# A mixture-of-experts and sparse-attention block with its normalisation, slot tables, shared expert and distance 64 rearranged

## Chip, cores and metric

The kernel runs on one core of one Trainium2 chip, in one launch. The metric is the device time in microseconds (us). Three runs of the kernel before took 621.63, 626.57 and 630.26 us, so its median is 626.57 us. Beside them stands one execution with the profiler on, which took 616.96 us; its span (first to last instruction) is 615.2 us.

## What is computed

Eight sequences of 512 tokens with 256 features go through a layer norm, then through two branches whose product is added to the input: an attention in which each token sees only the tokens at distances 0, 1, 2, 4, ..., 256 behind it, and a mixture of seven routed experts (two for each token) with one shared expert.

```python
xn = layernorm(x)                                  # x: (8, 512, 256), all float32
qkv = xn @ W_qkv + b_qkv                           # 16 heads of 16
attn = where(fenwick_mask(T), q @ k.T * Dh**-0.5, -inf)   # key s of query t: t-s in {0, 1, 2, 4, ..., 256}
s = softmax(attn) @ v @ W_proj + b_proj
sh = gelu(xn @ sw1 + sb1) @ sw2 + sb2              # shared expert
logits = xn @ gate_w.T + expert_bias               # 7 routed experts
topv, topi = top_k(logits, 2); w = softmax(topv)
routed = sum over the two chosen e of w_e * (gelu(xn @ rw1[e] + rb1[e]) @ rw2[e] + rb2[e])
out = x + s * silu(sh + routed)
```

## The kernel before

The host only reshapes; one core does all. A batch (one sequence) is 128 partitions by 4 token groups by 256 features. Every engine runs its own program; all five are written out from one list of stages, PLAN (function `plan`, with `attention`, `pv`, `shared`, `combines`, `tile_stages` and `weave`), so that the place of a stage in that list is its place on each engine that takes part in it. Engines meet only in semaphores. Loads, stores and copies between partitions are issued by SP, in the order of the list; an issue that waits holds everything behind it on SP. GpSimd (POOL) issues the gathers and scatters.

The stages, in the order in which they run:

- **Keys.** `stat(b)`: VectorE (DVE) takes mean and variance (L784, L787); POOL makes the inverse deviation (L540, L542). `norm(b)`: DVE multiplies two small columns (L792) and ScalarE (ACT) scales the four groups in place (L578). `txn`: TensorE (PE) transposes them (L937), ACT moves them to `xnt` (L583). `xnput`: SP stores the normalised rows to DRAM (L463), and behind the last of them loads the projection and the seven experts' weights (L465, L467). `k(b, t)`: PE makes keys and routing logits (L913, L915); ACT puts the keys in the place of the normalised rows (L592, L593). `q` makes queries in a PSUM tile of their own, `q_ps` (L920, L924).
- **Attention of a batch** has ten distances. For the first three (0, 128, 256; `WHOLE = 3`) the partner token lies in the same partition, so DVE multiplies queries by keys in place (`smul`, L828) and sums heads (`sred`, L833). For the seven others SP first copies the keys, shifted by the distance across partitions, into one of `KS = 4` buffers (`kshift`, L455 and L457). `sm1`, `sm2` are the softmax (DVE L839 to L858, ACT L625). `pv` multiplies values by probabilities (L883) in the same way, with values shifted into `VS = 4` buffers (`vshift`); the sums into `acc` are DVE's for the first three distances (L890) and POOL's for the seven others (L561). `attention(b)` holds the scores of batch b together with the values of batch b-1.
- **Routing.** `route` on DVE ranks the logits (L707 to L743), `rcount` on PE counts (L943 to L945), `rexp` on ACT makes the weights. Eight `inv` stages turn the token-to-slot map round: DVE writes two one-hot tables (L803, L806), POOL one product (L547), ACT eight scaled copies (L601), PE 16 matmuls (L952). The tables have two buffers each, and between two `inv` stages the list puts one other stage (values, queries or a piece of the shared expert). `tiles`, `found` finish the lists of rows to read and to write.
- **Shared expert** of a batch: `shup` (L985, ACT L615) and `shdn` (L924, ACT L621), stored to DRAM (L495). Batches 0 to 2 lie around the routing, 3, 4 and 5 in the attention of batches 1 and 2, 6 and 7 in that of batch 7 (`SHARED_AT`).
- **Tiles.** 70 tiles of 128 tokens of one expert each (`TILES_AT` spreads them over the attention of batches 1 to 6): POOL gathers the rows (L531), PE transposes (`tx`), multiplies (`up`), transposes (`th`), multiplies (`dn`) with ACT between (L637, L641, L645, L651), POOL scatters the result to DRAM (`yput`, L565). There are `XR = 8` buffers for gathered rows and `YR = 4` for results; ACT may write a result buffer again only when its scatter has landed.
- **Ends.** `gload(b)`: SP loads routed and shared rows (L508, L509), first when every scatter has landed; `gsum`: PE adds them (L1030 to L1032) and ACT takes the silu (L657); `comb`: DVE multiplies by the projected attention and adds the input (L896, L898); `store`: SP writes the result (L513) when `comb` is done. `ENDS_AT` puts three batches into the attention of batch 7 and the rest behind.

The list around the routing reads:

```python
    s += shared(0) + [("route",), ("rcount",), ("rexp",)] + shared(1)
    between = [("v", 0, 0), ("v", 0, 1), ("q", 1, 0), ("q", 1, 1), ("shup", 2, 0), ("shup", 2, 1), ("shdn", 2, 0), ("shdn", 2, 1)]
    for c in range(NCOL // INV):
        s += [("inv", c), between[c]]
```

## Time and profile before

| | |
|---|---|
| median of three runs | 626.57 us (621.63 to 630.26) |
| the profiled execution's own time | 616.96 us |
| its span | 615.2 us |
| busy: PE, PEld | 474.0 us (77%), 366.5 us (60%) |
| busy: DVE, POOL, ACT | 384.9 us (63%), 301.9 us (49%), 249.0 us (40%) |
| mean granted TensorE clock | 0.913 of full speed |
| DMA | 116.13 MB, mean 189 GB/s |

Busy shares are means over stages with different limits; the rows further below are taken stage by stage. Times in the rows are microseconds from the start of the span. In the timeline, a row gives the start, the length, the engine, the line, the operation, output and inputs, the count, and in brackets the engine's idle time before it with what ended that. A row with x4 merges four neighbours. PEld is the weight load of PE. SPq is SP's queue of DMA issues; an issue's length there includes what it waited for.

### The profile page before, as it was taken

Reading aid. Unit: us, or ns where it says so; the run is one execution under the profiler, and the core shown is the slowest. Engines: PE = TensorE matmul, PEld = TensorE weight load, DVE = VectorE, ACT = ScalarE, POOL = GpSimd, SP = SyncE. Lnnn points to the kernel's source line nnn. Section 1 sums busy time; section 2 is a strip of 40 time slices with the busy share of each in tenths; the row PEclk is TensorE's granted clock in tenths of the full one; section 3 lists DMA queues with packets and bytes.
Section 4 is the critical chain, followed back from the end, with each engine's and each line's share of the span. In section 5 each row is a group of like instructions: output and inputs, shape, how many; then the busy total and the mean of one; then the engine's idle time right before and its main releaser. Section 6 shows DMA issues by size and latency. Waiting matters only on the chain.

```text
span 615.2 us, 7248 instructions
## 1 busy us (share of the span) xinstructions
PE 474.0 (77%) x2138; PEld 366.5 (60%) x2138; DVE 384.9 (63%) x471; ACT 249.0 (40%) x588; POOL 301.9 (49%) x227
## 2 busy tenths in 40 slices
PE   0867781768697999896899799979998691839555
PEld 0756651556565777785778688868887450425223
DVE  6580018533389798789579559764958954573532
ACT  2565540243353544453355345535555162222111
POOL 2400000212055877886888888888887232133310
PEclk9998896898898999899899889979999797869878
DMA  9551495000086958976994995898599639299572
GB/s 303 192 173 69 150 277 171 34 2 0 19 218 176 259 168 233 247 205 180 272 260 141 257 246 159 229 261 220 148 258 238 253 92 310 75 311 258 165 254 69
DMA packets 48351, 116.13 MB, mean 189 GB/s; under 512 B 7543, under 2 KB 24184, under 8 KB 47291
## 3 DMA queue, kind: packets, MB, share of 16 engines
q1 hardware_dynamic: 41595, 98.10, 55.6%
q0 software_dynamic: 6720, 17.58, 10.5%
q8 instruction: 20, 0.33, 0.2%
q14 instruction: 16, 0.13, 0.1%
HBM read 35.95 MB, written 21.76 MB: 94 GB/s over the span
## 4 chain that ended last, share of the span: by engine, by line
PE 35%; DMA 19%; issue 10%; POOL 10%; DVE 10%; ACT 9%; SPq 6%; DVEq 0%; POOLq 0%; ACTq 0%
DMA routed<-ys,writes 9%; PE bank_d L915 9%; PE bank_d L924 5%; DMA w_e<-shared 5%; POOL acc L561 5%; PE q_ps L924 3%; PE prb_ps L952 3%; POOL xs L531 3%; SPq L455 3%; DMA vslots<-v 3%; POOL routed L565 2%; PE bank_d L1030 2%; ACT rows L578 2%; PE bank_d L1031 2%; PE bank_d L985 2%
## 5 line engine op out<-in xcount | busy, mean ns | idle before, releaser
L561 POOL TENSOR_TENSOR acc<-acc,vslots 128x1024 f32<-128x1024 f32 x56 | 134.2, 2396 | 96.6 <-DVE vslots L883 95.3
L915 PE MATMUL bank_d<-w_e,tile_f 128*128 x560 | 152.3, 397 | 0.0
L883 DVE TENSOR_TENSOR vslots<-vslots,prb_ps 128x1024 f32<-128x1024 f32 x56 | 67.9, 1216 | 83.4 <-DMA vslots<-v 83.4
L915 PEld LDWEIGHTS bank_d<-w_e,tile_f 128*128 128x128 f32 x560 | 101.4, 200 | 10.0 <-issue 0.5
L828 DVE TENSOR_TENSOR kslot<-q_ps,kslot 128x1024 f32<-128x1024 f32 x56 | 68.1, 1216 | 45.9 <-DMA kslot<-rows 45.9
L531 POOL DMA_INDIRECT xs<-normalised,reads x70 | 74.1, 1058 | 31.3 <-DVE slot_w L769 14.9
L565 POOL DMA_INDIRECT routed<-ys,writes x70 | 72.4, 1034 | 22.9 <-issue 16.7
L913 PE MATMUL bank_d<-brow,tile_row 128*128 128x256 f32 x140 | 55.8, 399 | 22.1 <-ACT tile_f L645 19.6
L651 ACT ACTIVATE ys<-bank_d,slot_w 128x256 f32<-128x256 f32 x70 | 33.2, 474 | 90.9 <-DMA routed<-ys,writes 64.0
L547 POOL TENSOR_TENSOR vslots<-vslots,cst 128x560 f32<-128x560 f32 x8 | 10.2, 1280 | 120.2 <-DVE vslots L806 120.2
L833 DVE TENSOR_REDUCE sco<-kslot 128x64 f32<-128x1024 f32 x56 | 67.2, 1210 | 0.0
L1030 PE MATMUL bank_d<-w_e,cst 128*128 128x512 f32 x32 | 20.8, 736 | 39.6 <-DMA w_e<-shared 39.6
L913 PEld LDWEIGHTS bank_d<-brow,tile_row 128*128 128x128 f32 x140 | 27.6, 197 | 27.7 <-ACT tile_f L645 23.4
L657 ACT ACTIVATE w_e<-bank_d 128x512 f32<-128x512 f32 x16 | 9.6, 597 | 69.1 <-PE bank_d L1032 69.1
L641 ACT ACTIVATE tile_f<-bank_d 128x256 f32<-128x256 f32 x70 | 26.9, 384 | 24.3 <-PE bank_d L915 24.2
L915 PE MATMUL bank_d<-wqkv,xnt 128*128 128x264 f32 x128 | 36.2, 416 | 0.0
L937 PE MATMUL bank_d<-cst,rows 128*128 128x128 f32 x64 | 10.8, 324 | 31.0 <-ACT rows L578 31.0
L1030 PEld LDWEIGHTS bank_d<-w_e,cst 128*128 128x128 f32 x32 | 6.6, 229 | 45.6 <-issue 45.5
L952 PE MATMUL prb_ps<-vslots,xs 128*128 128x140 f32 x128 | 21.0, 328 | 16.5 <-ACT vslots L601 16.5
L952 PEld LDWEIGHTS prb_ps<-vslots,xs 128*128 128x128 f32 x128 | 19.8, 229 | 19.7 <-issue 19.6
L924 PE MATMUL bank_d<-wp,mixt 128*128 128x256 f32 x128 | 31.3, 389 | 0.0
L985 PE MATMUL bank_d<-xnt,w_e 128*128 128x512 f32 x64 | 31.2, 624 | 0.0
(133 smaller groups left out, 894.7 us busy)
## 6 DMA issues: line engine op xcount, KB each, us to landing
kslot<-rows SPq DMA_DIRECT2D x24, 448.0 KB
vslots<-v SPq DMA_DIRECT2D x24, 448.0 KB
rows<-in_x SPq DMA_DIRECT2D x16, 512.0 KB, 8.4
w_e<-routed SPq DMA_DIRECT2D x8, 1024.0 KB, 7.1
normalised<-rows SPq DMA_DIRECT2D x8, 512.0 KB, 3.3
kslot<-rows SPq DMA_DIRECT2D x16, 256.0 KB
shared<-shb SPq DMA_DIRECT2D x16, 256.0 KB, 2.8
vslots<-v SPq DMA_DIRECT2D x16, 256.0 KB
```

Source lines behind the costliest of these rows:

```text
L531: pool.indirect_dma_start(xs[:, m % XR, :], None, xn_dram, bass.IndirectOffsetOnAxis(ap=reads[:, m:m + 1], axis=0), bounds_check=NT * P - ...
L561: pool.tensor_tensor(dst, dst, src, ALU.add).then_inc(pv_added, 1)
L565: pool.indirect_dma_start(routed_dram, bass.IndirectOffsetOnAxis(ap=writes[:, m:m + 1], axis=0), ys[:, m % YR, :], None, bounds_check=2 * ...
L828: dve.tensor_tensor(score_product(b, i), q_ps[:, lo:TC], src, ALU.mult).then_inc(smul_done, 1)
L833: dve.tensor_reduce(sco[:, first:TH, COLUMN[i]], score_product(b, i).rearrange("p (h n) -> p h n", n=DH), AX.X, ALU.add)\
L883: dve.tensor_tensor(dst.rearrange("p (h n) -> p h n", n=DH), src.rearrange("p (h n) -> p h n", n=DH), p, ALU.mult).then_inc(pv_done, 1)
L913: pe.matmul(o, pick, bias, start=True, stop=False)
L915: mm = pe.matmul(o, left(c), right(c), start=False, stop=c == CH - 1)
L924: mm = pe.matmul(dst[:, n * C:(n + 1) * C], left(n, c), right(c), start=False, stop=n == 1 and c == CH - 1)
L952: mm = pe.matmul(prb_ps[:, 0:2 * RT], by_place[c % 2][:, n, :], found[c % 2][:, n, :], start=c + n == 0, stop=c * INV + n == NCOL - 1)
L985: mm = pe.matmul(dst[:], w1_e[:, SHARED, c, i * P:(i + 1) * P], xnt[:, b, c * T:(c + 1) * T], start=c == 0, stop=c == CH - 1)
L1030: pe.matmul(o, ident, y[:, 2 * j:2 * j + 2, 0, :], start=True, stop=False)
```

## The change

1. The normalisation moves from ACT to DVE: one DVE instruction for each group (subtract the mean, multiply by the inverse deviation), no small column any more. The bias tables come one batch later in the list, and the store of normalised rows stands ahead of the transposes.
2. The first four shifted key copies stand behind all eight stores of normalised rows on SP, ahead of the attention of batch 0. The load of the projection and the experts moves behind the shared expert of batch 1 (`weights`).
3. The slot tables have three buffers (the third uses `acc0`), and the eight `inv` stages follow one another; values and queries come behind.
4. The shared expert of batches 2 to 7 stands in the attention of batch 1, ahead of its tiles (`SHARED_AT`, where `TILES_AT` now puts 3 tiles); its buffers are now those of the tiles (`tile_f`, `ys`), so the first two tiles wait for its last stores.
5. `YR = 8` result buffers, `VS = 5` value buffers.
6. Distance 64 is the fourth of `WHOLE`: no copies; DVE multiplies each half of the partitions by the other half's keys or values (two instructions for one), and DVE, not POOL, adds it.
7. In the ends the store of batch b-2 stands ahead of `comb(b-1)` in the list, so that SP has the next load in front of the store.

```diff
-DIST = [0, 128, 256, 1, 2, 4, 8, 16, 32, 64]
+DIST = [0, 128, 256, 64, 1, 2, 4, 8, 16, 32]
+HALF = 3
-WHOLE = 3
+WHOLE = 4
-VS = 4
+VS = 5
-YR = 4
+YR = 8
-TILES_AT = {1: 5, 2: 11, 3: 13, 4: 14, 5: 14, 6: 13}
+TILES_AT = {1: 3, 2: 13, 3: 14, 4: 14, 5: 13, 6: 13}
-SHARED_AT = {1: (3, 4), 2: (5,), 7: (6, 7)}
+SHARED_AT = {1: (2, 3, 4, 5, 6, 7)}
...
-        out += [("comb", b - 1), ("store", b - 1)] if b else []
+        out += [("store", b - 2)] if b >= 2 else []
+        out += [("comb", b - 1)] if b else []
         out += [("gload", b - 1 + GS)] if b and b - 1 + GS < B else []
-    return out
+    return out + [("store", B - 1)]
...
-        s += [("tables",)] if b == 0 else []
+        s += [("tables",)] if b == 1 else []
-            s += [("norm", b - 1), ("txn", b - 1, 0), ("txn", b - 1, 1), ("xnput", b - 1)]
+            s += [("norm", b - 1), ("xnput", b - 1), ("txn", b - 1, 0), ("txn", b - 1, 1)]
...
-            s += [("q", 0, t) for t in range(TT // 2)] + [("kshift", 0, WHOLE + i) for i in range(KS)]
+            s += [("q", 0, t) for t in range(TT // 2)]
         if b == B:
-            s += attention(0)
-    s += shared(0) + [("route",), ("rcount",), ("rexp",)] + shared(1)
-    between = [...]
-    for c in range(NCOL // INV):
-        s += [("inv", c), between[c]]
+            s += [("kshift", 0, WHOLE + i) for i in range(KS)] + attention(0)
+    s += shared(0) + [("route",), ("rcount",), ("rexp",)] + shared(1) + [("weights",)]
+    s += [("inv", c) for c in range(NCOL // INV)] + [("v", 0, 0), ("v", 0, 1), ("q", 1, 0), ("q", 1, 1)]
...
-        hs = sb("hs", [P, CH, T])
-        shb = [sb(f"shb{i}", [P, 2 * C])[:] for i in range(2)]
+        hs = tile_f[:, 0:2].rearrange("p a b n -> p a (b n)")
+        shb = [tile_f[:, 2].rearrange("p b n -> p (b n)"), ys[:, 0:2].rearrange("p b n -> p (b n)")]
...
-                    for t in range(b * TT, (b + 1) * TT):
-                        act.activation(rows[:, 1 + t, :], rows[:, 1 + t, :], ACT.Identity, bias=rstd[:, 2, t:t + 1],
-                                       scale=rstd[:, 1, t:t + 1]).then_inc(norm_done, 1)
...
+                    for t in range(b * TT, (b + 1) * TT):
+                        dve.tensor_scalar(rows[:, 1 + t, :], rows[:, 1 + t, :], mv[:, t, 0:1], rstd[:, 1, t:t + 1],
+                                          ALU.subtract, ALU.mult).then_inc(norm_done, 1)
...
-                    if c >= 2:
-                        dve.wait_ge(inv_done, c - 1)
+                    if c >= 3:
+                        dve.wait_ge(inv_done, c - 2)
...
+                    if m < 2:
+                        act.wait_ge(sh_out[0], 16 * B)
                     act.activation(hr_t[:, m % 2], src[:, 0:C], ACT.Copy).then_inc(free, 1)
...
+            def halves(a):
+                h = P // 2
+                return (slice(h, P), flat(a[0:h, 1:TT + 1, :])), (slice(0, h), flat(a[h:P, 0:TT, :]))
...
+                    if i == HALF:
+                        to = score_product(b, i)
+                        for into, source in halves(rows[:, b * TT:b * TT + TT + 1, :]):
+                            ins = dve.tensor_tensor(to[into, :], q_ps[into, :], source, ALU.mult)
+                        ins.then_inc(smul_done, 1)
```

The first place is SP at the start, from the stores of normalised rows (`normalised<-rows`) to the shifted key copies (`kslot<-rows`). Before:

```order
L463 DMA normalised<-rows 128x1024 x2
L455 DMA kslot<-rows 112x1024
...
L457 DMA kslot<-rows 8x1024
L463 DMA normalised<-rows 128x1024 x6
L465 DMA wp<-in_w_proj 128x2x256
L467 DMA w_e<-in_w 128x14x256 x2
L455 DMA kslot<-rows 112x1024
```

Now, on SP at the same place:

```order
L466 DMA normalised<-rows 128x1024 x8
L458 DMA kslot<-rows 112x1024
...
L498 DMA shared<-ys 128x512
L468 DMA wp<-in_w_proj 128x2x256
L470 DMA w_e<-in_w 128x14x256 x2
L458 DMA vslots<-v 112x1024
```

All key copies now stand behind the eight stores and ahead of the weights, which stand behind the first shared rows.

The second place is PE around the slot tables (`prb_ps<-vslots,xs`) and the shared expert (`bank_d<-xnt,w_e` is `shup`, `q_ps` are queries). Before:

```order
L952 MATMUL prb_ps<-vslots,xs 128x140 x8
L920 MATMUL q_ps<-brow,qkv_pick 128x512
L924 MATMUL q_ps<-wqkv,xnt 128x256 x4
L952 MATMUL prb_ps<-vslots,xs 128x140 x8
L985 MATMUL bank_d<-xnt,w_e 128x512 x2
```

Now, on PE at the same place:

```order
L970 MATMUL prb_ps<-vslots,xs 128x140 x16
L970 MATMUL prb_ps<-vslots,acc 128x140 x8
...
L938 MATMUL q_ps<-brow,qkv_pick 128x512
L942 MATMUL q_ps<-wqkv,xnt 128x256 x4
...
L1003 MATMUL bank_d<-xnt,w_e 128x512 x4
...
L1033 TENSOR_LOAD tile_ei
```

Nothing stands between the tables any more; behind the queries and values six whole shared batches follow, then the first tile, and only then the queries of batch 2.

The third place is SP in the ends: `w_e<-routed` is `gload`, `out_x<-w_e` is `store`. Before:

```order
L513 DMA out_x<-w_e 128x4x256 [waits o_made]
L455 DMA vslots<-v 112x1024 [waits pv_added,d_free2,d_free4]
L457 DMA vslots<-v 16x1024
L508 DMA w_e<-routed 128x2048 [waits d_free1,d_free4]
L509 DMA w_e<-shared 128x1024
```

Now, on SP at the same place:

```order
L511 DMA w_e<-routed 128x2048 [waits d_free2,d_free1]
L512 DMA w_e<-shared 128x1024
L458 DMA vslots<-v 96x1024 [waits pv_added,d_free0,d_free2]
L460 DMA vslots<-v 32x1024
L458 DMA vslots<-v 112x1024 [waits pv_added,d_free3,d_free0]
L458 DMA vslots<-v 15x1024
L460 DMA vslots<-v 1x16x64
L516 DMA out_x<-w_e 128x4x256 [waits o_made]
```

The third load (the first that follows a `gsum`) stood behind the first store; now it stands ahead of it.

## Rows read from the trace of the kernel before

**Rows 1.** Stretches: busy us (instructions) of each engine, granted clock, DMA share, GB/s
```profile
218.20:474.70 256.50, 235.58 (x1208) 198.28 (x1208) 196.34 (x197) 120.88 (x299) 211.75 (x159) 0.95 0.83 219
474.70:615.20 140.50, 89.61 (x254) 49.80 (x252) 74.06 (x68) 36.80 (x53) 37.28 (x17) 0.83 0.63 199
...
540.00:575.00 35.00, 23.51 (x63) 13.11 (x64) 15.57 (x17) 6.44 (x10) 9.85 (x5) 0.79 0.93 282
```

**Rows 2.** Timeline of DVE, the start of each phase
```profile
90.13 1.22 DVE L828 TENSOR_TENSOR kslot<-q_ps,kslot 128x1024 f32<-128x1024 f32 x1 [45.92 <-DMA kslot<-rows]
...
98.04 0.38 DVE L707 TENSOR_TENSOR lg<-lg,ebias 128x224 f32<-128x224 f32 x1
...
111.77 1.23 DVE L803 TENSOR_TENSOR xs<-cst,slot_f 128x1024 f32<-128x1024 f32 x1
...
167.80 0.23 DVE L763 TENSOR_SCALAR mixt<-prb_ps 128x70 f32<-128x70 f32 x1 [9.15 <-PE prb_ps L952]
...
174.69 1.22 DVE L828 TENSOR_TENSOR prod_a<-q_ps,rows 128x1024 f32<-128x1024 f32 x1
...
218.21 1.21 DVE L828 TENSOR_TENSOR prod_a<-q_ps,rows 128x1024 f32<-128x1024 f32 x1
...
474.67 1.21 DVE L828 TENSOR_TENSOR prod_a<-q_ps,rows 128x1024 f32<-128x1024 f32 x1
```

**Rows 3.** Timeline of SP's queue, first key copies and the stores behind them
```profile
27.68 1.60 SPq L455 DMA_DIRECT2D kslot<-rows  x2
...
36.12 34.92 SPq L463 DMA_DIRECT2D normalised<-rows  x6
```

**Rows 4.** Timeline of ACT: a normalisation, the last keys, first scaled tables
```profile
60.94 2.07 ACT L578 ACTIVATE rows<-rows,rstd 128x256 f32<-128x256 f32 x4
...
80.70 0.38 ACT L592 ACTIVATE rows<-bank_d 128x256 f32<-128x256 f32 x1 [0.56 <-PE bank_d L915]
...
81.71 0.38 ACT L592 ACTIVATE rows<-bank_d 128x256 f32<-128x256 f32 x1 [0.56 <-PE bank_d L915]
...
117.18 2.04 ACT L601 ACTIVATE vslots<-vslots,weight 128x70 f32<-128x70 f32 x8
```

**Rows 5.** Timeline of PE: transposes, slot tables, shared expert
```profile
63.15 1.07 PE L937 MATMUL bank_d<-cst,rows 128*128 128x128 f32 x8 [2.58 <-ACT rows L578]
...
119.37 3.78 PE L952 MATMUL prb_ps<-vslots,xs 128*128 128x140 f32 x16 [2.72 <-ACT vslots L601]
...
165.62 2.15 PE L952 MATMUL prb_ps<-vslots,xs 128*128 128x140 f32 x16 [2.72 <-ACT vslots L601]
...
173.48 3.60 PE L985 MATMUL bank_d<-xnt,w_e 128*128 128x512 f32 x8
...
181.94 3.60 PE L985 MATMUL bank_d<-xnt,w_e 128*128 128x512 f32 x8
```

**Rows 6.** Groups of DVE instructions, whole span: busy us, mean ns of one
```profile
L784 DVE BATCH_NORM_STATS2 stats<-rows 128x6 f32<-128x256 f32 x32 | 11.2, 411 | 4.1 <-DMA rows<-in_x 4.1
...
L855 DVE TENSOR_TENSOR prb_ps<-ex,red 128x512 f32<-128x512 f32 x8 | 10.3, 1287 | 0.3
...
L890 DVE TENSOR_TENSOR acc<-acc,part 128x768 f32<-128x768 f32 x8 | 7.7, 958 | 0.3
...
L679 DVE TENSOR_SCALAR kslot<-cst 128x128 f32<-128x128 f32 x1 | 0.3, 268 | 0.0
```

**Rows 7.** Timeline of POOL amid the tiles
```profile
336.31 2.38 POOL L561 TENSOR_TENSOR acc<-acc,vslots 128x1024 f32<-128x1024 f32 x1
338.84 1.03 POOL L531 DMA_INDIRECT xs<-normalised,reads  x1 [0.16 <-POOL acc L561]
340.18 1.01 POOL L565 DMA_INDIRECT routed<-ys,writes  x1 [0.31 <-issue]
```

**Rows 8.** Waits, whole span: us in total, times, longest
```profile
ACT ys L651 <- DMA routed<-ys,writes: 64.0, 27, 6.4
...
SPq L513 <- DVE w_e L898: 51.1, 6, 13.7
```

More of the change, by code:

```diff
@@ L243, in plan @@
         if n:
-            early = ends.index(("store", n - 1)) + 1
+            early = ends.index(("comb", n - 1)) + 1
             early, ends = ends[:early], ends[early:]
@@ L315, in build @@
         vslots = sb("vslots", [P, VS, TC])
-        prod = [sb("prod_a", [P, TC]), sb("prod_b", [P, (TT - 1) * C])]
-        part = sb("part", [P, (TT - 1) * C])
+        prod = [sb("prod_a", [P, TC]), sb("prod_b", [P, TC])]
+        part = sb("part", [P, TC])
         acc = [sb(f"acc{i}", [P, TT, C]) for i in range(2)]
@@ L463, in _ @@
                     sp.dma_start(xn_b[b], rows[:, 1 + b * TT:1 + (b + 1) * TT, :]).then_inc(xn_out[b], 16)
-                    if b == B - 1:
-                        sp.dma_start(wp[:], w_proj.rearrange("(c p) n -> p c n", p=P)).then_inc(wp_in, 16)
-                        for raw, dst in ((w1, w1_e), (w2, w2_e)):
-                            sp.dma_start(dst[:, 0:E], raw[0:E].rearrange("e (c p) n -> p e c n", p=P)).then_inc(experts_in, 16)
+                if kind == "weights":
+                    sp.dma_start(wp[:], w_proj.rearrange("(c p) n -> p c n", p=P)).then_inc(wp_in, 16)
+                    for raw, dst in ((w1, w1_e), (w2, w2_e)):
+                        sp.dma_start(dst[:, 0:E], raw[0:E].rearrange("e (c p) n -> p e c n", p=P)).then_inc(experts_in, 16)
                 if kind == "kshift":
@@ L555, in _ @@
                     b, i = a
-                    lo = DIST[i] if i < WHOLE else 0
+                    lo = DIST[i] if i < WHOLE and i != HALF else 0
                     pool.wait_ge(pv_done, b * ND + i + 1)
@@ L882, in _ @@
                         src = dst = vslots[:, n % VS, :]
-                    dve.tensor_tensor(dst.rearrange("p (h n) -> p h n", n=DH), src.rearrange("p (h n) -> p h n", n=DH),
-                                      p, ALU.mult).then_inc(pv_done, 1)
+                    if i == HALF:
+                        for into, source in halves(vbuf[b % 2][:]):
+                            ins = dve.tensor_tensor(dst[into, :].rearrange("p (h n) -> p h n", n=DH),
+                                                    source.rearrange("p (h n) -> p h n", n=DH), p[into], ALU.mult)
+                        ins.then_inc(pv_done, 1)
+                    else:
+                        dve.tensor_tensor(dst.rearrange("p (h n) -> p h n", n=DH), src.rearrange("p (h n) -> p h n", n=DH),
+                                          p, ALU.mult).then_inc(pv_done, 1)
                     if dve_adds(b, i) and i:
-                        lo = DIST[i] if i < WHOLE else 0
+                        lo = DIST[i] if i < WHOLE and i != HALF else 0
                         dve.wait_ge(pv_done, b * ND + i + 1)
```

50 lines of the change are left out of this document (24 added, 26 removed).

## Prediction, made before the changed kernel was run

> **What bounds the kernel now.** I read the stretches first [rows 1], then each engine's timeline at the ends of the phases [rows 2 to 5, 7], last the sums of waits [rows 8]. The reader is to see four phases with four different limits.
>
> *Keys, to 98.0 us.* DVE stands still for 45.92 us before the product at 90.13 [rows 2]: it needs the fifth shifted key copy. SP has that copy behind six stores of normalised rows, which hold it from 36.12 to 71.0 [rows 3], and behind the weights. The stores wait for the normalisation on ACT, which takes 2.07 us a batch [rows 4] in a loop: ACT normalises batch b+1 only when it has emptied the keys of an earlier batch, and PE then idles 2.58 us for it [rows 5]. The last keys leave PE's banks at 82.1 [rows 4], yet routing starts at 98.04 [rows 2].
>
> *Routing and tables, to 174.7.* From 98.04 to 111.77 DVE ranks; then eight tables take from PE's first at 119.37 to its last at 165.62 [rows 5], 6.6 us apart, as two buffers and the stages put between make DVE, ACT and PE take turns. The lists are begun at 167.80 and attention of batch 1 at 174.69 [rows 2].
>
> *Tiles, to 474.7.* From batch 2 (218.21) to batch 7 (474.67) [rows 2] POOL is busy 211.75 of 256.5 us, yet it is the limit, because each gather or scatter costs it more than its own length: 338.84 to 340.18 is 1.34, and an add takes 2.53 with the start behind it (336.31 to 338.84), some 2.27 where a scatter precedes it without a gap [rows 7]. POOL's 159 instructions there are 35 adds and 124 transfers: 35 x 2.27 + 124 x 1.33 = 244 us, 95% of the stretch. PE is busy 235.58, DVE 196.34 [rows 1]. ACT's 64.0 us of waits for scatters [rows 8] follow from POOL issuing them late.
>
> *Ends, 140.5 us.* No engine is busy over 64% and the clock is 0.83 [rows 1]. SP waits 51.1 us in all for results to store [rows 8], with the next load and value copies behind it.
>
> **The change part by part**, as points in time of the profiled execution.
>
> *Keys.* DVE gets 32 normalisations of 256 elements. A TENSOR_SCALAR of half the width took 0.27 [rows 6]; ACT's own took 2.07/4 = 0.52. These are the bounds; I take 0.4, between them since nothing of this shape is shown. With the statistics (11.2/8 = 1.4 a batch [rows 6], and some 0.4 for their aggregation) a batch is 3.4 us, so the eighth is done at about 37 (at 0.52: 41). PE then no longer waits: a batch is four groups 1.01 apart (80.70 to 81.71, where ACT waits for PE [rows 4]) plus some 0.85 of transposes (1.07 less what overlaps [rows 5]), 4.9 us. It starts at about 19.5 (an estimate: two normalisations after the start of the first near 13.6, and their transposes): 19.5 + 8 x 4.05 + 6 x 0.85 + queries 3.9 + 1.5 for a slow start = 62.5. The 3.9 is what a shared batch takes behind its first matmuls, 8.46 - 3.60 with a gap of about 1 [rows 5], for those are the same matmuls as a batch of queries or values. SP issues the key copies from 37; the first four took 8.4 us to issue (27.68 to 36.12 [rows 3]), and DVE, with its four in-place distances first (about 8 us of cover, at the prices below), ends batch 0 near 60. So routing starts at 63, for 98.04: **-35 us**. At 0.52 DVE ends at 65, which costs 2.
>
> *Waits added there.* The normalisation waits for POOL's deviation; behind it stand the next statistics, and one batch lies between, so nothing is late. The weights move some 10 us later on SP (to 81); their first use is the first tile, at 164, so 80 us cover them.
>
> *Tables.* Ranking keeps its 13.7 us; 1 us is added since ACT now makes the weights right behind the first shared batch. DVE starts the tables at 78, but ACT is busy with the shared expert of batch 1 until 81, so its first table is at 81 for 117.18 [rows 4]. One turn of DVE (about 2), ACT 2.04 and PE 2.15 with three hand-overs is 6.9 us; three buffers make that 2.3 each. 81 + 2.4 + 8 x 2.3 = 101.5 for 167.80 [rows 2], so **-31 us** more. If PE takes the 3.78 of its first table [rows 5] each time, it is 13 later. Values, queries (8 us on PE) and the softmax follow: attention of batch 1 starts at 110 for 174.69, -65 in sum.
>
> *Shared expert.* One batch takes 8.46 us (173.48 to 181.94, rows 5), and six now stand in front of the queries of batch 2: 109.5 + values 3.9 + 6 x 8.46 + 3 for the first tile + 3.9 = 171. DVE's own work there (43 us, below) ends near 157 and then waits. Before, batch 2 began at 218.21: the lead shrinks to 47, **+17 us**. The first two tiles wait for the last shared store, with other tiles' moves behind them on ACT; the store is issued as its bank is emptied, so I take that into the 3.
>
> *Distance 64.* POOL loses an add a batch, DVE gains one add and two half-partition instructions (a multiply in scores, one in values), each at the price of a whole one. From 0.958 for 768 elements [rows 6] an add of 1024 is 1.2. The halves are not shown: between 0.6 (half the work) and 1.2 (length sets it); I take 1.2, as all rows here go by length. That is 3.6 us a batch, DVE 196/5 = 39 to 43, under POOL's 48 to 51: hidden. Were POOL's cover gone, it would cost 3.6 x 8 = 29.
>
> *Tiles.* Eleven gathers are out by then; 128 transfers and 30 adds remain: 128 x 1.33 + 30 x 2.27 = 238, and at the same 95% 249. So 171 + 249 = 420 for 474.67: **-8 us**. More result buffers alone I cost at nothing: the waits of ACT are POOL's lateness. Five value buffers, the same.
>
> *Ends.* The shared batches 6 and 7 are gone from them (four stores of 0.25 MB), and 1.5 MB of distance 64. 140.5 us at 199 GB/s were 28 MB [rows 1], 25.5 now. At the best rate, 282 GB/s [rows 1], that is 90; unchanged it is 140.5. In between, DVE has 74 + 5 us, and the last batch adds a chain behind the last values of mix, projection, sum and store, some 20 us. Going through SP's new order, a load is never behind the store of the batch before; each store is still waited for by the silu two batches later. I take 110: **-30 us**.
>
> Sum: -35 - 31 + 17 - 8 - 30, with 1 of rounding, 615.2 - 86 = 529.5 of span. The profiled execution's own time is 1.76 above its span, so 531; the median of runs stands 626.57 / 616.96 = 1.0156 above that: 540.
>
> *A rule against it.* DVE's L855, with both inputs in SBUF, has a mean of 1.29 us, more than the wider L890 with 0.958 [rows 6], by whose price for an element it would take 0.64: something holds it at times. The Trainium skill (SBUF — State Buffer, section "SBUF: two separate sides") says that a DVE instruction with two SBUF inputs and a GpSimd instruction that reads SBUF exclude each other for their whole length. The trace agrees as far as L855 goes. The new add for distance 64 is of that kind; L890 beside it, of that kind too, is not stretched [rows 6]. By the row the sum stays; by the rule it could rise as in the third rival.
>
> **The rivals.**
>
> 1. *The ends stay as they are.* They are a chain of load, sum, silu, product and store through two buffers, and SP's order was only one of its links. For it: DMA moves 282 GB/s in part of them, so loads will be slow anyway. Against it: 51.1 us of SP's waits. Then 420 + 140.5 + 1.76 = 562, times 1.0156: 571.
> 2. *More than I take.* POOL runs without gaps (238), the ends go at DMA's best rate plus a last store (95): 171 + 238 + 95 + 1.76 = 506, so 514. For it: eight result buffers let PE run ahead. Against: PE itself is busy over 90% of that stretch.
> 3. *DVE's new adds stand behind POOL's.* 8 adds by up to 2.4 us [rows 7], 19 us if all lie on the path: 559. Against: POOL's first add of a batch waits for DVE's last, so they seldom meet.
> 4. *Slower: TensorE at its lower clock through the tiles.* The change packs PE's work closer. One table took 3.78 us and a later one 2.15 [rows 5], 1.76 times, which I take for the two levels of the clock, 1.2 and 2.4 GHz; at the lower one PE's 235 us become 414, bound the tiles in POOL's place and add 165 to 249: 707. It decides once PE's work there is over 249 us, and outweighs the rest from 249 + 86 = 335, 1.43 times. Against: granted clock 0.95 with PE busy 92% of the stretch [rows 1].
>
> **How the numbers follow.** Forecast 0.53 (its own range 515 to 565), ends unchanged 0.24, more 0.13, adds 0.05, lower clock 0.03; 0.02 is left for gains that cancel within 2%, which is about what a measurement of this kernel can tell from no change. The range reaches to both neighbours and some beyond, 505 to 590. Faster by over 2%: 0.53 + 0.24 + 0.13 + 0.05 = 0.95; same 0.02; slower 0.03.
>
> **What would show it right or wrong.** DVE's first ranking at 60 to 68; tables on PE 2.2 to 2.6 us apart and the lists at 98 to 106; six shared batches 8.5 apart, queries of batch 2 at about 168; POOL without waits for DVE in batches 3 to 5, 49 to 53 us each; from attention of batch 7 to the end 100 to 120. Wrong would be keys still waiting for the normalisation, a clock near half in the tiles, or DVE waiting for value copies through all batches with POOL idle.

## The result and the profile after

The changed kernel takes 538.88 us (median of four runs, 536.85 to 543.92), the kernel before beside it 624.10 us; the ratio is 0.866, 95% interval 0.857 to 0.876. The profiled execution took 539.52 us with a span of 537.6 us. So 77.6 us of span are gone, and these are the points at which DVE begins each phase:

| begun by DVE | before | predicted | after |
|---|---|---|---|
| first ranking | 98.04 | 63 | 66.27 |
| lists | 167.80 | 101.5 | 107.35 |
| attention of batch 1 | 174.69 | 110 | 116.14 |
| attention of batch 2 | 218.21 | 171 | 176.82 |
| attention of batch 7 | 474.67 | 420 | 428.78 |
| end of the span | 615.2 | 530 | 537.6 |

The timeline of DVE after, the same places as [rows 2]:

```profile
66.27 0.39 DVE L708 TENSOR_TENSOR lg<-lg,ebias 128x224 f32<-128x224 f32 x1 [7.17 <-ACT lg L590]
...
107.35 0.22 DVE L764 TENSOR_SCALAR mixt<-prb_ps 128x70 f32<-128x70 f32 x1
...
116.14 1.22 DVE L840 TENSOR_TENSOR prod_a<-q_ps,rows 128x1024 f32<-128x1024 f32 x1
...
176.82 1.22 DVE L840 TENSOR_TENSOR prod_a<-q_ps,rows 128x1024 f32<-128x1024 f32 x1
...
428.78 1.22 DVE L840 TENSOR_TENSOR prod_a<-q_ps,rows 128x1024 f32<-128x1024 f32 x1
```

The 45.92 us that DVE stood still for a key copy [rows 2] are gone; it now waits 7.17 us for the last logits. The timeline of PE shows the tables and the start of two of the six shared batches, for [rows 5]:

```profile
99.69 2.15 PE L970 MATMUL prb_ps<-vslots,acc 128*128 128x140 f32 x16 [0.57 <-POOL vslots L550]
102.40 2.15 PE L970 MATMUL prb_ps<-vslots,xs 128*128 128x140 f32 x16 [0.57 <-POOL vslots L550]
105.12 2.15 PE L970 MATMUL prb_ps<-vslots,xs 128*128 128x140 f32 x16 [0.57 <-ACT vslots L598]
118.85 3.60 PE L1003 MATMUL bank_d<-xnt,w_e 128*128 128x512 f32 x8
127.32 3.60 PE L1003 MATMUL bank_d<-xnt,w_e 128*128 128x512 f32 x8
```

Tables are 2.72 us apart where they were 6.6; a shared batch takes 8.47. The stretches that answer to [rows 1], tiles and ends (busy us and instructions of PE, PEld, DVE, ACT, POOL, then granted clock, DMA share, GB/s):

```profile
176.82:428.78 251.96, 238.15 (x1280) 203.17 (x1281) 219.50 (x211) 131.85 (x322) 206.36 (x157) 0.99 0.74 198
428.78:537.60 108.82, 67.61 (x193) 36.54 (x191) 80.77 (x73) 22.10 (x35) 37.33 (x17) 0.83 0.77 238
```

DVE has grown from 196 to 220 us in the tiles, so that three engines now stand between 206 and 238 us of 252. Part of DVE's growth is not work: the same softmax product (L857, 128x640) takes 0.82 us in one batch and 3.49 in another, where an add of POOL lies on it. The timelines of DVE and POOL:

```profile
213.25 3.49 DVE L857 TENSOR_TENSOR ex<-sco,red 128x640 f32<-128x640 f32 x1
...
264.42 0.82 DVE L857 TENSOR_TENSOR ex<-sco,red 128x640 f32<-128x640 f32 x1
...
213.67 2.37 POOL L564 TENSOR_TENSOR acc<-acc,vslots 128x1024 f32<-128x1024 f32 x1
```

Its mean in the tiles is 2.28 us, where it was 0.83 before; its neighbours L851 and L867 are stretched in the same way, as L839 and L855 were before.

The profile also follows the work that ended last back, at each step to what released it; this is the chain. In the tiles it runs first along PE's instructions, from 289 us along POOL's, from 340 to 373 along DVE's, and then along all three and the value copies. Pieces of it at the turns (start, length):

```profile
286.19 0.12 PE bank_d L931
286.32 0.88 PE bank_d L933 x4
...
289.08 1.53 POOL routed L568
...
337.61 2.38 POOL acc L564
340.07 0.96 DVE acc L908
...
369.81 3.44 DVE ex L857
```

So no one engine sets the tiles. Of the waits over the whole span, those that answer to [rows 8] and the greatest of DVE:

```profile
PE bank_d L1048 <- DMA w_e<-shared: 32.9, 5, 14.6
...
DVE red L862 <- ACT ex L622: 30.7, 4, 14.2
...
DVE vslots L901 <- DMA vslots<-v: 20.0, 6, 5.4
...
DVE acc L908 <- POOL acc L564: 11.7, 3, 4.7
```

And of SP's own queue, over the whole span:

```profile
SPq L516 <- DVE w_e L916: 40.0, 7, 10.7
```

ACT's 64.0 us of waits for scatters are no longer among the waits above 6 us; SP still waits 40.0 us for results to store (51.1 before).

### The profile page after: what moved, and what is told of

Its sections match the earlier page's. It is cut to its first block, busy times and chain, and to the rows that moved or that the text cites. A ratio compares the mean times of both kernels' runs of the same rounds, so it can differ in the third digit from the quotient of the medians.

```text
span 537.6 us, 7211 instructions
## 1 busy us (share of the span) xinstructions
PE 451.2 (84%) x2138; PEld 353.4 (66%) x2138; DVE 433.4 (81%) x519; ACT 228.5 (42%) x550; POOL 295.1 (55%) x219
## 4 chain that ended last, share of the span: by engine, by line
PE 49%; DVE 19%; DMA 8%; POOL 8%; issue 7%; ACT 4%; SPq 4%; POOLq 0%; DVEq 0%; ACTq 0%
PE bank_d L933 16%; PE bank_d L942 11%; PE bank_d L1003 5%; DMA w_e<-shared 4%; DVE sco L845 3%; PE q_ps L942 3%; POOL acc L564 3%; PE bank_d L931 2%; POOL routed L568 2%; POOL xs L534 2%; DVE acc L908 2%; DVE kslot L840 2%; PE bank_d L938 2%; DMA xs<-normalised,reads 2%; SPq L458 2%
## 5 line engine op out<-in xcount | busy, mean ns | idle before, releaser
L564 POOL TENSOR_TENSOR acc<-acc,vslots 128x1024 f32<-128x1024 f32 x48 | 115.9, 2414 | 88.1 <-DVE vslots L901 86.7
L933 PE MATMUL bank_d<-w_e,tile_f 128*128 x560 | 145.5, 383 | 0.1
L901 DVE TENSOR_TENSOR vslots<-vslots,prb_ps 128x1024 f32<-128x1024 f32 x48 | 57.7, 1210 | 20.0 <-DMA vslots<-v 20.0
L840 DVE TENSOR_TENSOR kslot<-q_ps,kslot 128x1024 f32<-128x1024 f32 x48 | 58.3, 1215 | 1.5 <-DMA kslot<-rows 1.5
L931 PE MATMUL bank_d<-brow,tile_row 128*128 128x256 f32 x140 | 53.5, 382 | 5.8 <-ACT tile_f L644 4.8
L845 DVE TENSOR_REDUCE sco<-kslot 128x64 f32<-128x1024 f32 x48 | 57.4, 1209 | 0.0
L1048 PE MATMUL bank_d<-w_e,cst 128*128 128x512 f32 x32 | 19.6, 697 | 32.9 <-DMA w_e<-shared 32.9
L550 POOL TENSOR_TENSOR vslots<-vslots,cst 128x560 f32<-128x560 f32 x8 | 16.1, 2009 | 53.3 <-DVE vslots L812 53.3
L638 ACT ACTIVATE tile_f<-bank_d 128x256 f32<-128x256 f32 x70 | 26.8, 383 | 32.5 <-PE bank_d L933 32.5
L908 DVE TENSOR_TENSOR acc<-acc,part 128x768 f32<-128x768 f32 (+2 forms) x24 | 23.2, 968 | 12.4 <-POOL acc L564 11.7
L1039 PE MATMUL bank_d<-cst,xs 128*128 128x128 f32 x140 | 27.2, 276 | 6.0 <-DMA xs<-normalised,reads 6.0
L931 PEld LDWEIGHTS bank_d<-brow,tile_row 128*128 128x128 f32 x140 | 26.8, 191 | 8.1 <-ACT tile_f L644 5.9
L862 DVE TENSOR_REDUCE red<-ex 128x64 f32<-128x640 f32 x8 | 6.5, 815 | 30.7 <-ACT ex L622 30.7
L942 PE MATMUL q_ps<-wqkv,xnt 128*128 128x256 f32 x128 | 30.6, 382 | 0.0
```

The lines of the kernel that those rows point to most:

```text
L564: pool.tensor_tensor(dst, dst, src, ALU.add).then_inc(pv_added, 1)
L840: dve.tensor_tensor(score_product(b, i), q_ps[:, lo:TC], src, ALU.mult).then_inc(smul_done, 1)
L845: dve.tensor_reduce(sco[:, first:TH, COLUMN[i]], score_product(b, i).rearrange("p (h n) -> p h n", n=DH), AX.X, ALU.add)\
L901: dve.tensor_tensor(dst.rearrange("p (h n) -> p h n", n=DH), src.rearrange("p (h n) -> p h n", n=DH), p, ALU.mult).then_inc(pv_done, 1)
L908: dve.tensor_tensor(to, to, dst, ALU.add).then_inc(pv_added, 1)
L931: pe.matmul(o, pick, bias, start=True, stop=False)
```

## The experiments

Each kernel undoes, adds or leaves out one thing in the changed kernel, if nothing else is said. Phases are taken from DVE's first instructions as in the table above: "tiles" are batches 2 to 6, "ends" from attention of batch 7 to the end of the span. Ratios are to the kernel before on the same chip.

| kernel | first ranking | ranking to attention 1 | batch 1 | tiles | ends | run, us | ratio (95%) |
|---|---|---|---|---|---|---|---|
| changed kernel | 66.3 | 49.9 | 60.7 | 252.0 | 108.8 | 538.9 | 0.857 to 0.876 |
| norm_on_act | 98.4 | 51.5 | 60.7 | 253.5 | 108.4 | 574.7 | 0.917 to 0.933 |
| tables_in_turns | 64.8 | 58.2 | 57.9 | 253.0 | 106.7 | 546.4 | 0.872 to 0.886 |
| tables_two_buffers | 64.7 | 54.4 | 60.7 | 252.5 | 107.1 | 542.0 | 0.865 to 0.882 |
| distance64_copied | 65.0 | 49.9 | 61.5 | 253.0 | 112.2 | 544.2 | 0.864 to 0.881 |
| four_result_buffers | 65.6 | 49.9 | 60.7 | 269.6 | 109.7 | 553.7 | 0.883 to 0.893 |
| ends_order_back | 65.2 | 49.9 | 60.7 | 252.9 | 114.3 | 546.1 | 0.873 to 0.883 |
| shared_6_7_late | 64.1 | 49.8 | 46.2 | 253.1 | 114.0 | 529.3 | 0.844 to 0.854 |
| token_product_on_dve | 64.1 | 49.0 | 60.7 | 254.9 | 108.6 | 536.7 | 0.857 to 0.866 |
| no_expert_bias | 65.1 | 49.9 | 60.8 | 255.4 | 109.9 | 539.1 | 0.863 to 0.873 |
| small_pool_adds | 66.2 | 49.9 | 60.7 | 238.1 | 107.3 | 523.4 | 0.837 to 0.847 |
| three_end_buffers | 64.7 | 49.9 | 46.2 | 255.9 | 112.2 | 532.0 | 0.853 to 0.863 |
| late_shared_and_token | 64.4 | 49.1 | 46.2 | 252.2 | 112.8 | 527.2 | 0.844 to 0.852 |

Where two intervals overlap, the run alone does not part the two kernels; the phase can, since the phases that an edit does not touch repeat within about 2 us up to attention of batch 2, and tiles and ends within about 4. So the differences of 3 to 6 us in the ends that follow are little above this spread (106.7 to 109.9 in kernels that leave the ends alone).

### The keys: norm_on_act

```diff
-                        dve.tensor_scalar(rows[:, 1 + t, :], rows[:, 1 + t, :], mv[:, t, 0:1], rstd[:, 1, t:t + 1],
-                                          ALU.subtract, ALU.mult).then_inc(norm_done, 1)
+                    dve.scalar_tensor_tensor(rstd[:, 2, part_of], mv[:, part_of, 0], -1.0, rstd[:, 1, part_of],
+                                             ALU.mult, ALU.mult).then_inc(nb_done, 1)
...
+                        act.activation(rows[:, 1 + t, :], rows[:, 1 + t, :], ACT.Identity, bias=rstd[:, 2, t:t + 1],
+                                       scale=rstd[:, 1, t:t + 1]).then_inc(norm_done, 1)
```

> Edit: only the normalisation goes back to ACT (with DVE's small column ahead of it); all else as in the changed kernel, whose first ranking on DVE is at 66.27 us and whose profiled execution took 539.52. Theory (keys were bound by ACT's loop of normalisation and emptying of banks): the eighth normalisation is done near 70 again instead of 36.5, PE waits for ACT's rows some 2.6 us a batch, the first ranking is at 88 to 96, all later stages shift by as much, the run takes 560 to 570. Rival (the place of the key copies in SP's queue made the gain, not the engine of the normalisation): the ranking stays at 66 to 72 and the run at 539 to 545.

The ranking is at 98.44, where it was at 98.04 before the change: every microsecond of the gain in this phase goes back. That is more than expected (88 to 96), and so is the run, 574.7 us for 560 to 570. The waits up to 98.5 us show DVE without its key copies and PE without ACT's rows:

```profile
DVE kslot L846 <- DMA kslot<-rows: 41.8, 2, 41.3
PE bank_d L961 <- ACT rows L581: 32.9, 7, 17.3
```

The timeline of SP's queue, its stores of normalised rows:

```profile
17.20 60.17 SPq L466 DMA_DIRECT2D normalised<-rows  x8
```

The eight stores, which wait for the normalisation, end at 77.37 instead of 36.85, and the key copies stand behind them. SP's new order by itself, which this kernel keeps, gives nothing; the new engine with the old order was not tried.

### The tables: tables_in_turns, tables_two_buffers, token_product_on_dve

Two buffers (in both of the first two kernels), and in tables_in_turns also four stages between:

```diff
-                    if c >= 3:
-                        dve.wait_ge(inv_done, c - 2)
+                    if c >= 2:
+                        dve.wait_ge(inv_done, c - 1)
...
-    s += [("inv", c) for c in range(NCOL // INV)] + [("v", 0, 0), ("v", 0, 1), ("q", 1, 0), ("q", 1, 1)]
+    between = [("v", 0, 0), ("v", 0, 1), ("q", 1, 0), ("q", 1, 1)]
+    for c in range(NCOL // INV):
+        s += [("inv", c)] + between[c:c + 1]
```

> Edit: two buffers for the slot tables, and the four stages of values and queries between the first four tables, as before; the six shared batches stay where the change put them. Changed kernel: eight tables some 2.75 us apart, lists begun at 107.35, attention of batch 1 at 116.14. Theory (DVE, ACT and PE take turns, and what stands between them adds to the turn): the first two tables 6 to 7 us apart, the next two some 4.2, the rest 3.5, lists at 118 to 122; values and queries are then done, so attention of batch 1 is at 120 to 128, and the run takes 543 to 551. DVE's second table (L812) is back at 0.73 us if POOL beside it is what makes it 1.66. Rival (the pieces of the shared expert between them made the slow tables): tables 2.8 to 3.5 apart, attention of batch 1 at 112 to 117, run 535 to 541.

> Edit: two buffers instead of three for the slot tables, order as in the changed kernel. Theory (a turn of DVE, ACT and PE is 6.9 us with its hand-overs, two buffers make it 3.5 for each table where three gave 2.75): lists at 112 to 114 for 107.35, run 543 to 547. Rival (DVE's own two tables, 2.75 a pair, set the pace, so the third buffer does nothing): lists within 1 us of 107.35 and the run at 538 to 541.

With both back, lists come at 119.11 and attention of batch 1 at 122.98, inside what the theory gave; the run is 7.5 us slower (theory 543 to 551). With two buffers alone the ranking-to-lists time is 110.26 - 64.68 = 45.58 us against 41.08: the third buffer is worth 4.5 us, close to the theory, and the lists at 110.26 are short of the expected 112 to 114 mainly because this ranking came 1.6 us earlier. The run, 541.95, lies between the two forecasts. The timeline of DVE and POOL in tables_in_turns holds a table made alone and one made beside POOL:

```profile
82.10 2.04 POOL L552 TENSOR_TENSOR vslots<-vslots,cst 128x560 f32<-128x560 f32 x1 [47.16 <-DVE vslots L814]
83.08 1.66 DVE L814 TENSOR_TENSOR vslots<-cst,slot_f 128x560 f32<-128x560 f32 x1
...
96.41 0.73 DVE L814 TENSOR_TENSOR vslots<-cst,slot_f 128x560 f32<-128x560 f32 x1
97.22 1.12 POOL L552 TENSOR_TENSOR vslots<-vslots,cst 128x560 f32<-128x560 f32 x1 [5.70 <-DVE vslots L814]
```

Apart, they take 0.73 and 1.12 us; side by side 1.66 and 2.04, each longer by some 0.92. The third kernel takes POOL away:

```diff
-                    pool.tensor_tensor(found[c % 3][:, :, 0:RT], by_tile[c % 3],
+                    dve.wait_ge(places_made, c + 1)
+                    dve.tensor_tensor(found[c % 3][:, :, 0:RT], by_tile[c % 3],
```

> Edit: the product of the slot tables with the token numbers goes from POOL (2.0 us beside DVE's second table) to DVE, so POOL does nothing while the tables are made. Theory (DVE's second table, 1.66 us for 560 elements where it was 0.73 before, is held by POOL's product beside it): it falls back to 0.7 to 0.8, the product takes 0.7 to 0.8 on DVE, tables 2.7 to 2.9 us apart, lists at 107 to 109, run 538 to 541. Rival (it is long for another reason, such as ACT's copies or where its third buffer lies): it stays near 1.66, tables 3.4 to 4.2 apart, lists at 112 to 118, run 543 to 550.

Its groups of DVE, from 64 to 113 us:

```profile
L810 DVE TENSOR_TENSOR vslots<-vslots,cst 128x560 f32<-128x560 f32 x8 | 5.9, 743 | 0.3
L806 DVE TENSOR_TENSOR vslots<-cst,slot_f 128x560 f32<-128x560 f32 x8 | 5.9, 734 | 0.0
```

The table is back at 734 ns (mean 1542 in the changed kernel) and the product costs 743, so that the pace stays: tables 2.57 us apart, ranking to lists 40.83. The theory holds: POOL beside it is what stretched it. The lists, at 104.89, come earlier than forecast, of which 2.2 us are this ranking's. The run, 536.74, is not parted from 538.88.

### The tiles: four_result_buffers, distance64_copied, no_expert_bias, small_pool_adds

```diff
-YR = 8
+YR = 4
```

> Edit: YR = 4 instead of 8, nothing else. Theory (ACT's 64 us of waits for scatters were POOL's lateness, so that more buffers are worth nothing): ACT waits for scatters again, 30 to 60 us in all, and the tiles stay at 250 to 256 us, run 538 to 543. Rival (PE runs ahead of POOL with eight buffers, and that is part of the gain): tiles 260 to 275 us, run 548 to 562.

Here my theory fell: the tiles take 269.63 us and the run 553.66, as the rival said. The stretch of its tiles:

```profile
176.12:445.75 269.63, 242.59 (x1263) 207.15 (x1264) 222.14 (x211) 127.11 (x317) 209.90 (x158) 0.95 0.70 191
```

Three of the waits in it:

```profile
ACT ys L652 <- DMA routed<-ys,writes: 52.2, 14, 7.0
...
DVE red L862 <- ACT ex L622: 34.2, 5, 7.9
...
POOL acc L564 <- DVE vslots L901: 20.2, 5, 8.6
```

The reader is to follow it downwards: ACT waits for a scatter, the exponential of the softmax stands behind that on ACT, DVE waits 34.2 us for it (2.0 in the changed kernel's tiles), and POOL, which does the scatters, 20.2 us for DVE's products (9.0). PE, too, waits 26.4 us for tiles that ACT writes (4.8 in the changed kernel); the way over DVE and the way over PE were not taken apart. In the chain of these tiles the landing of scatters has 14.2%, in that of the changed kernel's tiles nothing.

Distance 64 copied and added by POOL again:

```diff
-DIST = [0, 128, 256, 64, 1, 2, 4, 8, 16, 32]
-WHOLE = 4
+DIST = [0, 128, 256, 1, 2, 4, 8, 16, 32, 64]
+WHOLE = 3
```

> Edit: distance 64 as before: copied by SP, added by POOL; the five value buffers stay. Theory (POOL's instructions set the pace of the tiles): five adds more in batches 2 to 6 at 2.27 make 11 us there, some 2 to 4 more in the ends, 550 to 556. Rival (PE, busy 238 of 252 us of the tiles in the changed kernel, sets it, and DVE now stands close behind with 219): POOL's adds are hidden, DVE loses 3.6 us a batch, tiles 245 to 253 us, run 533 to 542.

The tiles take 253.00 us, 1.0 more and not 11; the ends 3.4 more, to which SP's copies and 1.5 MB return. The run, 544.2, lies between the two forecasts, and the tiles speak for the rival. Their stretch:

```profile
176.31:429.31 253.00, 236.42 (x1269) 200.77 (x1267) 204.28 (x197) 131.81 (x321) 215.77 (x158) 0.98 0.81 215
```

And POOL's wait for DVE in it:

```profile
POOL acc L564 <- DVE vslots L901: 1.3, 1, 1.3
```

POOL has 9.4 us more, DVE 15.2 less, and POOL's wait for DVE falls from 9.0 to 1.3 us. POOL's added work takes the place of its waits, and DVE waits longer for POOL's sums (22.8 us for 11.7). This left two candidates for the limit: PE, busy 94.5% of the tiles, or POOL after all. Two kernels that leave work out were to part them. The first leaves out the experts' biases:

```diff
-                    tokens(dst[:, 0:C], lambda c: xs_t[:, m % 2, c * P:(c + 1) * P],
+                    plain(dst[:, 0:C], lambda c: xs_t[:, m % 2, c * P:(c + 1) * P],
...
-                    tokens(dst[:, 0:C], lambda c: hr_t[:, m % 2, c * P:(c + 1) * P],
+                    plain(dst[:, 0:C], lambda c: hr_t[:, m % 2, c * P:(c + 1) * P],
```

> Edit: the two matmuls that add an expert's bias are left out of every tile (so the output lacks the experts' biases); ACT, DVE, POOL and every DMA do what they did. PE loses 2 x 0.38 us a tile, some 51 us of its 238 in batches 2 to 6. Theory (PE's own work sets the pace of the tiles, since five adds more on POOL moved them by 1 us only): the tiles shrink from 252 to 222 to 240 us, where DVE (219.5 busy) or POOL (206) comes next, and the run takes 510 to 528. Rival (POOL's gathers and scatters set it, as the prediction had it): tiles 249 to 255 us, run 535 to 541.

Nothing moves: tiles 255.4 us, run 539.11. The 139 bias matmuls that the changed kernel's trace has in its tiles, 53.1 us in their own row, are gone, and PE's busy time falls by 6 only, as the stretch of the tiles shows:

```profile
175.71:431.11 255.40, 232.39 (x1148) 192.83 (x1149) 223.32 (x212) 132.74 (x323) 209.69 (x158) 0.95 0.75 197
```

The granted clock is 0.95 for 0.99, which may cost PE some 9 us (an estimate, 0.04 of 232), far less than the 53. Nor was 53 what PE had to give: in the changed kernel's chain above, a bias matmul stands with 0.12 us (L931), not with the 0.38 of its row, since it overlaps its neighbours; 139 of them are some 17 us (an estimate), of which the clock may take back 9. And the chain of this kernel leaves PE early and then stays on POOL, to 391 us:

```profile
232.04 0.88 PE bank_d L938 x4
...
233.70 1.80 POOL xs L534
...
387.87 2.37 POOL acc L564
```

So PE alone does not set the tiles; POOL stands so close behind it that a lighter PE gains nothing. The second leaves out most of the sums over shifted distances:

```diff
-                    pool.tensor_tensor(dst, dst, src, ALU.add).then_inc(pv_added, 1)
+                    pool.tensor_tensor(dst[:, 0:16], dst[:, 0:16], src[:, 0:16], ALU.add).then_inc(pv_added, 1)
```

> Edit: POOL's six adds of a batch take 16 columns instead of 1024 (so most of the sum over the shifted distances is left out); every wait, copy, gather and scatter stays. POOL loses some 2.2 us an add, 66 us of its 206 busy in batches 2 to 6. Theory (POOL's instructions with their gaps, 206.4 busy and 28.6 between issues of the 252, set the pace, and the five adds of the copied distance 64 fell into its last waits): tiles 222 to 240 us, where DVE's 219.5 is next, run 510 to 528. Rival (no engine's work sets it, as leaving out PE's matmuls moved nothing; it is the round from value copy to product, add and next copy, or the tiles' own chain): 246 to 255 us, run 533 to 541.

The stretch of its tiles:

```profile
176.80:414.90 238.10, 234.67 (x1280) 202.25 (x1280) 207.22 (x212) 131.76 (x322) 140.53 (x160) 0.99 0.76 209
```

The tiles fall to 238.1 us, 13.9 less, and the run to 523.35, 15.5 less. So POOL's adds are on the path, as the theory has it, at its upper end: 65.8 us of POOL's work bring 13.9, then something else is the limit. It is PE: the chain of these tiles runs along PE's instructions from the start to 398 us, and PE's busy share is 98.6%. Two things went at once, however: DVE's busy time is 12.3 us less, because its softmax products are no longer stretched beside POOL's adds (L857 back at 0.82 us). How much of the 13.9 is POOL's own time and how much that stretching was not parted.

### The ends: ends_order_back, shared_6_7_late, three_end_buffers

```diff
-        out += [("store", b - 2)] if b >= 2 else []
-        out += [("comb", b - 1)] if b else []
+        out += [("comb", b - 1), ("store", b - 1)] if b else []
```

> Edit: in the ends each store stands right behind its sum in the list again, ahead of the next load. Changed kernel: from attention of batch 7 to the end 108.8 us, SP waits 40.0 us for results to store. Theory (SP's order was one link of the chain; my sum gave the ends 30 us without saying how much of it is the order): 10 to 25 us longer ends, 549 to 563, and SP waits 50 us or more. Rival (the ends became shorter because two shared batches and the copies of distance 64 left them): within 3 us, 537 to 543.

The ends grow by 5.5 us (114.31) and the run by 7.2, between the two forecasts. SP's waits in the ends:

```profile
SPq L514 <- DVE w_e L914: 53.8, 7, 11.0
```

They are 40.0 in the changed kernel: of 13.8 us more of SP's waits 5.5 reach the end.

```diff
-SHARED_AT = {1: (2, 3, 4, 5, 6, 7)}
+SHARED_AT = {1: (2, 3, 4, 5)}
...
+        if b == 7:
+            s += shared(6) + shared(7)
         main = attention(b)
```

> Edit: the shared expert of batches 6 and 7 stands behind the last tile, ahead of attention of batch 7, instead of in batch 1; the second buffer of the ends moves to the gathered rows' memory so that the shared weights stay. Theory (one shared batch costs 8.46 us where PE bounds the stage, as in batch 1, and PE is busy only 31 of the first 55 us of the ends): batch 1 is 16.9 us shorter, the ends grow by 5 to 12, run 527 to 535. Rival (the ends became shorter because these two left them): the ends grow by 17 to 30, run 539 to 552.

The theory holds, though batch 1 is shorter by 14.5 us and not by 16.9: batch 1 takes 46.21 us for 60.68 and the ends 113.96 for 108.82, so two shared batches cost 14.5 us in batch 1 and 5.1 in the ends. The run is 529.25 us, 9.6 less. The two stretches:

```profile
113.92:160.13 46.21, 41.73 (x160) 28.76 (x159) 41.33 (x44) 16.75 (x27) 20.65 (x13) 1.00 0.69 200
...
413.24:527.20 113.96, 85.32 (x247) 47.51 (x245) 80.87 (x73) 27.24 (x43) 37.33 (x17) 0.89 0.75 238
```

In batch 1, DVE's 41.33 us are now level with PE's 41.73. In the ends PE has 17.7 us more work and the clock is higher, 0.89 for 0.83.

A third buffer for the ends, on top of that:

```diff
-GS = 2
+GS = 3
```

> Edit: on top of shared_6_7_late (529.25 us, ends 113.96), three buffers instead of two for the batches of the ends; the third lies in the memory of the gathered rows and the results, free by then. Theory (the ends are a chain load, sum, silu, product through two buffers, in which PE still waited 18.6 us for loads): a load starts one batch earlier, ends 102 to 110, run 517 to 525. Rival (the loads are bound by what DMA moves, 238 GB/s there): ends 112 to 116, run 527 to 531.

112.17 us of ends, 1.8 less, and a run of 531.95, nothing gained: the rival's times. Its reason, a DMA that moves no more, is not shown: the mean is 234 GB/s, but three stretches of 18.7 us in these ends move 297 to 363. The third buffer did what it was for, as PE waits 10.5 us for loads (18.6 without it); in its place PE now waits 9.6 us for sums of POOL.

### Together: late_shared_and_token

It holds the two diffs of shared_6_7_late and token_product_on_dve.

> Edit: shared_6_7_late and token_product_on_dve in one kernel, the two edits that came out fastest. Theory (one shortens batch 1, the other the tables, by 0 to 2 us): run 526 to 530, the ends 112 to 116, routing to lists 40.5 to 41. Rival (the product's gain was the spread of runs alone): run 528 to 532, nothing below shared_6_7_late.

527.20 us, ratio 0.848 (0.844 to 0.852): 11.7 us below the changed kernel, and the fastest that computes everything. From shared_6_7_late it is not parted (2.0 us, inside the intervals).

## Why the prediction was right, and where its steps were not

540 was forecast and 538.88 measured. That they meet within 1.1 us is partly luck: the sum gave 531 for the profiled execution, which took 539.52, and the 1.0156 by which I put the median above it came out at 538.88 / 539.52 = 0.999. Of the five terms none is off by more than 4.2 us, and in sum they promised 8.4 us too much (86 for 77.6); several of the reasons given for them did not hold.

- **Keys, -35: measured -31.8.** The price of a group was 0.34 us (1.35 for four, for 0.4 taken), and the eighth normalisation was done at 36.5 (37 forecast). The keys on PE came 4.93 us apart, as forecast. Some 2 of the 3 us were lost at the start: the statistics of batch 1 waited 2.11 us for their input, with the first normalisation behind them, at 15.50 instead of 13.6. norm_on_act shows that without the new engine of the normalisation the whole term is gone; the copies' place behind the stores, which I named beside it, carries nothing alone.
- **Tables, -31: measured -26.8** (ranking to attention of batch 1, from 76.65 to 49.87; to the lists, where the 31 was worked out, -28.7). A table was to take 2.3 us and took 2.72. The step that failed is "three buffers make that 2.3 each": the turn divided by three leaves out that DVE makes its own two tables one after the other, 1.22 + 1.66 us with little overlap, the second stretched by POOL's product from 0.73. As for the parts: buffers and the four stages between account for 8.4 us (tables_in_turns), of which the third buffer is 4.5. The other 18.4 us were not tried by themselves; one part should be the shared batch that stood between the tables and now stands in batch 1, where it costs 8.47.
- **Shared expert, +17: measured +17.2**, one batch 8.47 us for 8.46. shared_6_7_late gives 14.5 us for two from the other side, less than twice the price, since DVE is then level with PE in batch 1.
- **Tiles, -8: measured -4.5** (252.0 for 249; 238 at the stated share is 250). The limit was named in part: small_pool_adds takes 13.9 us off, no_expert_bias nothing, yet the chain runs along PE as well as POOL, and with POOL's adds gone along PE alone. "POOL is the limit" fits because PE stands level with it. Two steps failed. "More result buffers alone I cost at nothing: the waits of ACT are POOL's lateness" is wrong by 17.7 us of tiles and 14.8 of the run. The waits were a link of a ring (scatter, ACT, then the exponential and DVE, or PE, and back to POOL), which the eight buffers open; with four, the tiles take 13.1 us more than before (269.6 for 256.5), with eight 4.5 less. The trace of before could have told: scatters on their way to memory make 20.3% of its chain in the tiles, in pieces such as these:

```profile
241.17 6.25 DMA routed<-ys,writes
...
296.35 9.10 DMA routed<-ys,writes
```

  And "35 adds by 2.27" counted each add as time on the path: the five of distance 64, 11 us on paper, moved the tiles by 1.0. POOL's sum of 238 us came near (206 busy and 28.6 between issues), but the share of 95% laid on it hid a wait for DVE of 9.0 us, 1.3 with distance 64 copied.
- **Distance 64, "hidden".** DVE's price was right (1.22 for the add, 2.46 for two halves, so a half costs what a whole one does). In the tiles POOL got 9.4 us lighter and DVE 15.2 heavier, and the two cancel to 1.0; a gain of 3.4 us shows in the ends, hardly more than the spread there.
- **Ends, -30: measured -31.7.** I gave no split. Undone one at a time, SP's order is worth 5.5 us, two shared batches 5.1 and distance 64 3.4, 14.0 in sum, each uncertain by the spread. The other 17.7 come from the parts together or from parts not undone. In the trace of before, DVE waits 29.5 us in the ends for value copies and in the changed kernel not at all; there SP's queue had shared stores, value copies, result stores and loads in one row. Putting all three back together was not tried, nor the five value buffers by themselves, so that this is the cause is argued, not shown.

Of the rivals, the unchanged ends failed by 32 us; the gap-free POOL failed, since the tiles stayed at 252; the lower clock did not come (0.99 in the tiles). DVE's new adds were not stretched by POOL: 1.22 to 1.23 us each. But the rule set against the sum did come true elsewhere: the softmax products L851, L857 and L867 were stretched beside POOL's adds, by 12.5 us in the tiles against 7.7 before (the excess over the 0.33, 0.82 and 0.70 us that they take in small_pool_adds), and DVE's add of 768 columns, which waited for nothing before, waited 11.7 us for POOL's sums in three batches.

## What to carry to other kernels

A wait for a buffer is not free because the engine that frees it is the limit: look for what stands behind the waiting instruction on its own engine (here the softmax's exponential), and whether that feeds the limit again. The chain in the trace of before shows it: the scatters stand on it. Where three engines are each busy for 80 to 95% of a stretch, a piece of work moved from one to another is paid in waits of the first for the second; leave the work out, and look where the chain goes then, for two engines of equal length hide each other. Two shared batches cost 14.5 us in batch 1, where PE is busy 54.47 of 60.68 us, and 5.1, a third of that, in the ends, where PE waited 32.9 us for loads: place work by the stretch's limit, not by the first free place.

## What the runs showed of the hardware

- A DVE instruction with two inputs in SBUF and a POOL instruction on SBUF took turns: 0.73 and 1.12 us apart, 1.66 and 2.04 side by side. The Trainium skill (SBUF — State Buffer, section "SBUF: two separate sides") has it that whichever starts first keeps the other out for its whole length; the rows of the tables agree with that. In the changed kernel the timelines of DVE and POOL read:

```profile
97.37 1.21 DVE L809 TENSOR_TENSOR xs<-cst,slot_f 128x1024 f32<-128x1024 f32 x1
...
97.53 2.04 POOL L550 TENSOR_TENSOR vslots<-vslots,cst 128x560 f32<-128x560 f32 x1 [0.68 <-DVE vslots L812]
98.51 1.66 DVE L812 TENSOR_TENSOR vslots<-cst,slot_f 128x560 f32<-128x560 f32 x1
```

  POOL's product ends at 99.57, so its 1.12 us would have begun at 98.45, within 0.13 of the end of DVE's first table (98.58); DVE's second ends at 100.17, so its 0.73 would have begun at 99.44, within 0.13 of POOL's end. In the softmax the one that waits is DVE, for 2.67 us in the rows of the result, although its product (213.25) is shown as begun 0.42 us ahead of POOL's add: there the rows agree that one waits, not that the first to start goes first. I had weighed this rule against the adds, where it did not show, and not against the tables, each of which came 0.4 us later than forecast, nor against the softmax.
- The rows of matmuls overlap: 53.1 us of them fewer took 6 us off PE's busy time. The Trainium skill (Perfetto Trace Analysis, section "Identifying Performance Opportunities") holds the busy share of matmuls for no good measure of how close the engine is to its peak, and names the arithmetic done and the share of the weight loads instead; here PE has 94.5% and PEld 203 of 252 us, 81%, and no run shows which is nearer.
- POOL's busy share says too little here: it is busy 206 of 252 us, but behind its gathers and scatters lie gaps of some 0.3 us ("issue"), 28.6 us in all, in which nothing that the profile shows holds it up.
- An instruction of DVE on 64 partitions takes as long as one on 128 with as many elements in each: 1.22 us for 64x1024 and for 128x1024. The two halves of distance 64 in the timeline of DVE:

```profile
184.51 2.46 DVE L837 TENSOR_TENSOR prod_b<-q_ps,rows 64x1024 f32<-64x1024 f32 x2
```
